# Level tokens of two images in the two partition halves, in a vision tower on one core

**Profiler page.** One profiled execution on the slowest core, in us unless ns is written; L12 is line 12 of the kernel. 1 busy time (PEld: TensorE's weight loads), 2 busy tenths in 40 slices (PEclk: granted clock), 3 DMA queues, 4 the chain that ended last, 5 costly groups with the idle time before them and its releaser, 6 DMA issues.

```text
span 328.0 us, 9233 instructions
## 1 busy us (share of the span) xinstructions
PE 294.6 (90%) x3404; PEld 237.8 (73%) x3404; DVE 194.1 (59%) x596; ACT 140.1 (43%) x324; POOL 138.3 (42%) x159
## 2 busy tenths in 40 slices
PE   8899898988989999999988999998769999999920
PEld 3884555676469999999877777774338899999920
DVE  6992545483834544442546888776847556555516
ACT  3232444543728666667343335440024445445500
POOL 4771100040283644322032566865054666765320
PEclk9999999999999999999999999999799999999985
DMA  6744999011179666620300000000038676777127
GB/s 184 143 115 148 419 402 329 0 44 54 36 236 290 209 194 184 194 85 26 99 0 2 4 23 14 13 15 29 9 103 276 215 205 173 212 209 200 38 82 241
DMA packets 23624, 44.72 MB, mean 136 GB/s; under 512 B 4980, under 2 KB 14328, under 8 KB 23592
## 3 DMA queue, kind: packets, MB, share of 16 engines
q1 hardware_dynamic: 16504, 34.27, 32.8%
q0 software_dynamic: 4160, 7.72, 8.7%
q10 hardware_dynamic: 2928, 2.29, 2.4%
HBM read 37.59 MB, written 6.69 MB: 135 GB/s over the span
## 4 chain that ended last, share of the span: by engine, by line
PE 64%; DVE 19%; DMA 9%; issue 4%; ACT 2%; POOL 1%; SPq 1%; DVEq 0%; POOLq 0%
PE ps L703 60%; PE ps L706 4%; DMA y_rows<-ys,did 2%; DMA xg<-xn_rows,gid 2%; DMA w2a<-in_low 2%; DVE w_space L1976 1%; DMA w_space<-in_w1a 1%; DMA w2a<-y_rows 1%; DVE stats L1610 1%; DVE ohr L1786 1%; DVE w_space L1530 1%; DVE w2a L1524 1%; DVE w_space L1973 1%; DVE mv L1612 1%; DVE H L2010 1%
## 5 line engine op out<-in xcount | busy, mean ns | idle before, releaser
L703 PE MATMUL ps<-xgT,w_space 64*128 64x128 f32 x1092 | 69.8, 276 | 1.5 <-DMA w_space<-in_w1a 0.8
L703 PEld LDWEIGHTS ps<-xgT,w_space 64*128 64x128 f32 x1092 | 65.0, 188 | 5.5 <-issue 2.9
L703 PE MATMUL ps<-w_space,hT 64*128 64x192 f32 x728 | 67.5, 329 | 0.5 <-DVE ys L1884 0.5
L703 PEld LDWEIGHTS ps<-w_space,hT 64*128 64x128 f32 x728 | 58.8, 188 | 0.9 <-issue 0.6
L635 POOL DMA_INDIRECT y_rows<-ys,did x36 | 36.3, 1010 | 51.9 <-DVE ys L1884 51.9
L626 POOL DMA_INDIRECT xg<-xn_rows,gid x38 | 36.9, 971 | 38.3 <-DVE did L1813 24.8
L703 PE MATMUL ps<-ones 128*128 128x512 bf16 x152 | 40.4, 411 | 1.2 <-DVE ones L1501 1.2
L602 POOL TENSOR_TENSOR rstd<-var_eps,mhalf 128x1 f32<-128x1 f32 (+1 forms) x28 | 16.6, 592 | 53.6 <-DVE var_eps L1616 53.4
L1867 DVE COPY xgT<-ps 128x256 f32<-128x256 f32 x38 | 16.1, 424 | 30.7 <-PE ps L706 24.8
L1385 ACT ACTIVATE w_space<-w2b 128x768 f32 x23 | 19.4, 844 | 28.5 <-PE ps L703 20.3
L1372 ACT ACTIVATE hT<-ps,b1a 128x128 f32<-128x128 f32 x90 | 24.9, 378 | 10.8 <-PE ps L703 10.8
(11 more groups left out here) (231 smaller groups left out, 468.6 us busy)
## 6 DMA issues: line engine op xcount, KB each, us to landing
w_space<-in_w1b SPq DMA_DIRECT2D x23, 384.0 KB
w_space<-in_w1a SPq DMA_DIRECT2D x15, 576.0 KB, 4.0
w2a<-in_w2a SPq DMA_DIRECT2D x8, 576.0 KB, 7.6
w2b<-in_w2b SPq DMA_DIRECT2D x8, 384.0 KB, 12.7
xn_rows<-xn SPq DMA_DIRECT2D x16, 96.0 KB, 1.6
region<-bn_rows ACTq DMA_DIRECT2D x2, 384.0 KB
b2a<-in_b2a SPq DMA_DIRECT2D x1, 768.0 KB, 13.2
y_rows<-ys SPq DMA_DIRECT2D x1, 768.0 KB, 11.4
```

The costliest lines, as they stand in the source:

```text
L703: return nc.tensor.matmul(o, l, r, start=start, stop=stop)
```

**Timings so far.**

| | before |
|---|---|
| median of 3 runs | 330.36 us (330.11 to 331.26) |
| the profiled execution | 329.89 us, span 328.0 us |
| TensorE matmul busy | 294.6 us (90% of the span) |
| VectorE busy | 194.1 us (59%) |
| ScalarE busy | 140.1 us (43%) |
| GpSimd busy | 138.3 us (42%) |
| chain that ended last, matmuls of L703 | 60% of the span |
| mean granted TensorE clock | 0.978 |

**Task.**

```python
def _level(x, idx, W, b, p, gp):
    Bsz, C, H, _ = x.shape
    h = H // p
    t = x.reshape(Bsz, C, h, p, h, p).transpose(0, 2, 4, 3, 5, 1).reshape(Bsz, h * h, p * p * C)
    t = t[:, idx]
    t = t.reshape(Bsz, h * h // gp, gp * p * p * C)
    return t @ W.T + b
...
outs = [_level(x, idx, W, b, p, GP) for idx, W, b, p in Ws]
n_tokens = outs[0].shape[1]
outs = [outs[0]] + [_interp_linear(o, n_tokens) for o in outs[1:]]
y = jnp.concatenate(outs, axis=-1)
return y @ Wf.T + bf
```

**Patch.** Images 2r and 2r + 1 take the lower and the upper half of the partitions: the level products are issued once per half, each with its own output half, and weights and biases are stored twice, once per half. The folded products of two images go to two neighbouring banks and are evicted by one instruction. The first fusions issue the token products of two images next to each other and then the two interpolations. The second-half token product moves ahead of the first input transposes, and the first fusion of second halves ahead of the first qkv matmul. Fillers are placed anew.

```diff
--- before.py
+++ after.py
@@ -67,7 +67,7 @@
 XW = D + E
 
 Y3_BANKS = (1, 0, 7, 6)
-Z_BANKS = (7, 2, 3, 6)
+Z_BANKS = (6, 2)
 PARTS = [(0, (0, 1)), (0, (2, 3)), (1, (0, 1, 2, 3))]
 PAIRS = [u for t in range(HALF) for u in (t, t + HALF)]
 
@@ -235,10 +235,11 @@
         w0t = first(48, EMBED)
         w1t = first(DH, 2 * EMBED)
         w2t = first(DH, 8 * EMBED)
-        tb = first(EMBED, 3)
-        wft = first(EMBED, 3 * D)
-        y0t = first(EMBED, 2 * 512)
-        y12t = first(EMBED, IMAGES * (L1 + L2))
+        tb = first(P, 3)
+        wft = first(P, 3 * D)
+        y0t = first(P, 2 * P)
+        y0t_second = first(EMBED, 512)
+        y12t = first(P, 2 * (L1 + L2))
         zz = first(L1 + L2 + 1, IMAGES * D)
         BC = 4 * D // P
         bn = first(P, 5 * BC)
@@ -752,19 +753,41 @@
                 last.then_inc(pe_t, 1)
 
             def level0_tokens(part, bk):
-                n, images = PARTS[part]
-                lo, size = images[0] * P, len(images) * P
-                pe.wait_ge(tok_copied, (2, 3, 5)[part])
-                mm(bank(bk, EMBED, size, lo), w0t, t0[:, n * 512 + lo:n * 512 + lo + size]).then_inc(pe_y, 1)
-
-            def fused(n, b, bk, part):
-
-                pe.wait_ge(level_copied, 4 + b + 2 if n == 0 else 4 + IMAGES + 1)
-                for i in (b, b + 1):
-                    o = bank(bk, P, D, (i - b) * D)
-                    mm(o, y0t[:, n * 512 + i * P:n * 512 + (i + 1) * P], wft[:, 0:D], True, False)
-                    last = mm(o, cst[0:L1 + L2 + 1, C_A + n * P:C_A + (n + 1) * P], zz[:, i * D:(i + 1) * D],
-                              False, True)
+
+                pe.wait_ge(tok_copied, 2 + part)
+                for h in range(2):
+                    i = 2 * part + h
+                    last = mm(ps[h * EMBED:(h + 1) * EMBED, bk, part * P:(part + 1) * P], w0t, t0[:, i * P:(i + 1) * P])
+                last.then_inc(pe_y, 1)
+
+            def level0_second():
+
+                pe.wait_ge(h_copied, 1)
+                pe.wait_ge(tok_copied, 5)
+                mm(bank(7, EMBED), w0t, t0[:, 512:]).then_inc(pe_y, 1)
+
+            def from_levels(n, i, o):
+
+                return mm(o, cst[0:L1 + L2 + 1, C_A + n * P:C_A + (n + 1) * P], zz[:, i * D:(i + 1) * D], False, True)
+
+            def fused_side_by_side(r):
+
+                pe.wait_ge(level_copied, 4 + r)
+                for h in range(2):
+                    half = slice(h * EMBED, (h + 1) * EMBED)
+                    mm(bank(Z_BANKS[r] + h, P, D), y0t[half, r * P:(r + 1) * P], wft[half, 0:D], True, False)
+                for h in range(2):
+                    last = from_levels(0, 2 * r + h, bank(Z_BANKS[r] + h, P, D))
+                last.then_inc(pe_h, 1)
+
+            def fused_second(r):
+
+                pe.wait_ge(level_copied, 6)
+                for h in range(2):
+                    o = bank(7, P, D, h * D)
+                    i = 2 * r + h
+                    mm(o, y0t_second[:, i * P:(i + 1) * P], wft[0:EMBED, 0:D], True, False)
+                    last = from_levels(1, i, o)
                 last.then_inc(pe_h, 1)
 
             def xtr(t, n, at, ready=xn_ready):
@@ -807,47 +830,54 @@
             pick(5, 0, 2)
             pe.wait_ge(tokw_in, 96)
             level0_tokens(0, 3)
-            level0_tokens(1, 6)
+            level0_tokens(1, 3)
             for j in range(2):
-                mm(bank(2, EMBED, IMAGES * L1), w1t[:, j * EMBED:(j + 1) * EMBED],
-                   t1.rearrange("p (b j n) -> p j b n", b=IMAGES, j=2)[:, j], j == 0, j == 1)
+                for h in range(2):
+                    mm(ps[h * EMBED:(h + 1) * EMBED, 2, 0:2 * L1].rearrange("p (r n) -> p r n", r=2),
+                       w1t[:, j * EMBED:(j + 1) * EMBED],
+                       t1.rearrange("p (r h j n) -> p h j r n", r=2, h=2, j=2)[:, h, j], j == 0, j == 1)
             pe.wait_ge(tok_copied, 4)
             for j in range(8):
-                last = mm(bank(2, EMBED, IMAGES * L2, IMAGES * L1), w2t[:, j * EMBED:(j + 1) * EMBED],
-                          t2.rearrange("p (b j n) -> p j b n", b=IMAGES, j=8)[:, j], j == 0, j == 7)
+                for h in range(2):
+                    last = mm(ps[h * EMBED:(h + 1) * EMBED, 2, 2 * L1:2 * L1 + 2 * L2].rearrange("p (r n) -> p r n", r=2),
+                              w2t[:, j * EMBED:(j + 1) * EMBED],
+                              t2.rearrange("p (r h j n) -> p h j r n", r=2, h=2, j=8)[:, h, j], j == 0, j == 7)
             last.then_inc(pe_y, 1)
             pick(5, 2, 4)
             pe.wait_ge(picked, GROUPS - 1)
 
-            pe.wait_ge(level_copied, 4)
-            for b in range(IMAGES):
-                mm(ps[0:L1, Z_BANKS[b], 0:D], y12t[:, b * L1:(b + 1) * L1], wft[:, D:2 * D])
-                mm(ps[L1:L1 + L2, Z_BANKS[b], 0:D], y12t[:, IMAGES * L1 + b * L2:IMAGES * L1 + (b + 1) * L2],
-                   wft[:, 2 * D:3 * D]).then_inc(pe_y, 1)
-                filler(1, 0)
-            fused(0, 0, 7, 0)
-            filler(3, 0)
-            fused(0, 2, 6, 1)
-            level0_transposed(2, 2)
+            pe.wait_ge(level_copied, 3)
+            for r in range(2):
+                for h in range(2):
+                    half = slice(h * EMBED, (h + 1) * EMBED)
+                    mm(ps[0:L1, Z_BANKS[r] + h, 0:D], y12t[half, r * L1:(r + 1) * L1], wft[half, D:2 * D])
+                    last = mm(ps[L1:L1 + L2, Z_BANKS[r] + h, 0:D], y12t[half, 2 * L1 + r * L2:2 * L1 + (r + 1) * L2],
+                              wft[half, 2 * D:3 * D])
+                last.then_inc(pe_y, 1)
+            filler(2, 0)
+            fused_side_by_side(0)
+            fused_side_by_side(1)
+            filler(2, 0)
+            level0_transposed(2, 4)
             filler(6, 0)
+            level0_second()
+            filler(2, 0)
             pe.wait_ge(consts_ready, 4)
             pe.wait_ge(bnw_ready, 2)
 
             xtr(0, 0, 0)
             xtr(1, 1, 1)
-            pe.wait_ge(tok_copied, 5)
+            fused_second(0)
+            pe.wait_ge(h_copied, 2)
             qkv(0)
-            level0_tokens(2, 7)
             xtr(2, 2, 2)
             qkv(1)
-            pe.wait_ge(h_copied, 2)
             qtr(0)
-            fused(1, 0, 7, 2)
             xtr(3, 3, 3)
             qkv(2)
             qtr(1)
             pe.wait_ge(h_copied, 3)
-            fused(1, 2, 7, 2)
+            fused_second(1)
             qkv(3)
             qtr(2)
             filler(2, 0)
@@ -1262,19 +1292,20 @@
                 act.activation(t0[:, n * 512 + lo:n * 512 + lo + size], bank(bk, 48, size, lo), ACT.Copy
                                ).then_inc(tok_copied, 1)
 
-            def level0_bias(part, bk):
-                n, images = PARTS[part]
-                lo, size = images[0] * P, len(images) * P
-                act.wait_ge(pe_y, (1, 2, 4 + IMAGES)[part])
-                act.activation(y0t[:, n * 512 + lo:n * 512 + lo + size], bank(bk, EMBED, size, lo), ACT.Identity,
-                               bias=tb[:, 0:1]).then_inc(level_copied, 1)
-
-            def fused_copy(n, b, bk):
+            def level0_bias(n, bk):
+
+                act.wait_ge(pe_y, (2, 6)[n])
+                if n == 0:
+                    act.activation(y0t, bank(bk, P, 2 * P), ACT.Identity, bias=tb[:, 0:1]).then_inc(level_copied, 1)
+                else:
+                    act.activation(y0t_second, bank(bk, EMBED), ACT.Identity, bias=tb[0:EMBED, 0:1]).then_inc(level_copied, 1)
+
+            def fused_copy(n, b):
 
                 t = n * HALF + b
                 act.wait_ge(pe_h, t // 2 + 1)
-                act.activation(H[:, t:t + 2, :], bank(bk, P, 2 * D).rearrange("p (t n) -> p t n", t=2), ACT.Copy
-                               ).then_inc(h_copied, 1)
+                src = bank(7, P, 2 * D).rearrange("p (t n) -> p t n", t=2) if n else ps[:, Z_BANKS[b // 2]:Z_BANKS[b // 2] + 2, 0:D]
+                act.activation(H[:, t:t + 2, :], src, ACT.Copy).then_inc(h_copied, 1)
 
             def xt0(t):
                 act.wait_ge(pe_xt, t + 1)
@@ -1295,28 +1326,26 @@
             act.wait_ge(pe_t, 4)
             act.activation(t2, bank(7, DH), ACT.Copy).then_inc(tok_copied, 1)
             level0_bias(0, 3)
-            level0_bias(1, 6)
             act.wait_ge(pe_y, 3)
-            N1 = IMAGES * L1
-            act.activation(y12t[:, 0:N1], bank(2, EMBED, N1), ACT.Identity, bias=tb[:, 1:2]).then_inc(level_copied, 1)
-            act.activation(y12t[:, N1:], bank(2, EMBED, IMAGES * L2, N1), ACT.Identity, bias=tb[:, 2:3]
-                           ).then_inc(level_copied, 1)
-            for b in range(IMAGES):
-                act.wait_ge(pe_y, 3 + b + 1)
-                act.activation(zz[0:L1 + L2, b * D:(b + 1) * D], ps[0:L1 + L2, Z_BANKS[b], 0:D], ACT.Copy
-                               ).then_inc(level_copied, 1)
-            fused_copy(0, 0, 7)
-            fused_copy(0, 2, 6)
-            level0_copy(2, 2)
+            N1 = 2 * L1
```

(19 more changed lines are left out.)

**Outcome.** Run time went down by 1.1%.

The changed kernel took 326.53 us (median of four executions, 325.80 to 328.64), the kernel before 330.57 us in the same comparison: a ratio of 0.9885, 95% interval 0.9851 to 0.9918. It is faster by about 4.0 us, where 2.2 us had been forecast; the median lies 0.07 us under the low end of the range given. Ratios here leave out executions that ran slow as a whole, the medians do not, and the profiles of two experiments (the fillers alone, and the second half put back) are of such an execution.

The account below looks back on a forecast made before the run. The prediction took TensorE's queue to bound the changed stretch; its terms, -2.2 + 2.7 - 3.1 + 0.4 = -2.2 us, gave 328.2 us, range 326.6 to 329.9.

Parts of the forecast that it names:

- TensorE bounds the stretch, and fewer evictions alone buy nothing: From 21.14 to 35.87 us TensorE's queue sets the time; ScalarE's evictions wait for it, so fewer alone gain nothing.
- Folded products and first fusions, from 9.6 to 7.4 us: From 26.10 to 35.69 us: products 3.6 us, fusions 1.7 us a pair, two fillers 0.4 us; minus 2.2 us.
- Ahead of the first qkv 2.7 us more, behind it 3.1 us less: Second-half token product and fusion move ahead of the first qkv, plus 2.7 us, and leave the later loop, minus 3.1 us.
- The levels would cost 0.4 us more: Level products, 22.06 to 25.07 us: twice the matmuls at half width, third level's sixteen not halving in time; plus 0.4 us.
- Nothing later absorbs it: After the rebuilt stretch: the whole minus 2.2 us is kept, since the next stage starts from the same queue.
- The strongest slow case: Column-split level matmuls run serially at double cost, plus 3 us, and the longer queue before qkv isn't given back: 331.8 us.

**Why the prediction was right in its direction and short by half.**

The main cause: TensorE's queue set the pace from the level tokens to the qkv matmuls, and the change took 4.25 us out of it (32.85 to 28.60 us from the first level product to the fifth qkv). That agrees with the measured gain of 4.0 us, 330.57 to 326.53 us. In that stretch each part was undone by itself. With the first fusions one image at a time the stretch grew by 1.42 us, with the old fillers by 1.40, with the level products one output half after the other by 0.73; the second-half work put back behind the first qkv cost 0.97 us by the part of its trace that ran at full clock. These are 4.52 us; the four more fillers that the change put ahead of the first qkv took about 0.4 of them back, an estimate from the 0.97 and the net 0.57 (3.08 less 2.51) by which that part of the queue got shorter.

- *TensorE bounds the stretch, and fewer evictions alone buy nothing:* right. With four evictions split in two again the stretch took 28.61 us.
- *Folded products and first fusions, from 9.6 to 7.4 us:* right in its mechanism, too small: 6.78 us were measured. The eight folded products took 3.58 us, forecast 3.6. The first fusions of two images were put at 1.7 us and took 1.34 (2.67 for all four). Two products in different row halves share one 0.53 us step (29.98 to 30.51), and two interpolations in a row take 0.85, where each of these matmuls took 0.52 by itself before. The Trainium skill's page "TensorEngine Tiling (Array Packing)", section "Key Properties", says that changing the tiling mode drains TensorE, while different tiles can load weights and multiply in parallel. By that rule the old order, which changed operand height at every matmul, lost twice; the trace agrees, with 2.09 us for two images in that order and 1.38 and 1.29 side by side, but no run shows the drain by itself.
- *Ahead of the first qkv 2.7 us more, behind it 3.1 us less:* right; 2.51 and 3.08 were measured. The move gains because TensorE had waited there, 0.91 us for ScalarE's copies and 0.36 us for VectorE, and both waits are filled.
- *The levels would cost 0.4 us more, since there are twice the matmuls at half the width and the sixteen narrow ones should not halve in time:* this is the term that failed. They cost 0.86 us less, 2.08 in place of 2.94 us, and that is 1.26 of the 2.05 us by which the sum was short; folded products and fusions are 0.62 of the rest. The overlap was counted for row halves, where the qkv matmuls showed it, and put at nothing for output halves, of which the trace before had no pair of equal shape. Products in different output halves do run beside each other. All of the gain is in the first two levels, which went from 1.00 and 0.92 us to 0.58 and 0.49. The narrow products of the third level only broke even, sixteen in 1.01 us against eight of twice their width in 1.02, and the fear was right for them in a row: issued one output half after the other they took 1.72 us.
- *Nothing later absorbs it:* right up to the expert network, which began 33.43 us behind the fifth qkv against 33.15. Beyond that single executions differ by more than the forecast's error (spans of 323.9 to 326.7 us): the profiled one lost 1.0 us to a wait behind its first scattered write.
- *The strongest slow case, column-split products one after another at double cost, 331.8 us:* no run showed it; even in the worse order the levels took 2.80 us, less than before. Its time does not follow from its own terms: with 3 us more for the levels and nothing given back behind the first qkv the sum is -2.2 + 2.7 + 3.0 = +3.5 us, or 333.9 us.

**What to carry to other kernels.**

Where TensorE's queue is the pace, order it so that neighbours use different row or output halves and so that one operand shape follows itself; the same fusion matmuls in another order were worth 1.4 us here, the same level products 0.7 us. Look for a wait on a copy and put independent TensorE work into it. Count fillers as work wherever the queue around them has no waits, but look at the granted clock of every execution once they are gone.

**What the runs showed of the hardware that was not expected.**

- Two float32 products with the same input partitions but different output halves overlap: sixteen products of 32 columns took 1.01 us from start to start alternating between halves and 1.72 us with eight of a half in a row.
- They need not be neighbours in the queue. With two products of 128 columns of one half in a row and then two of the other, the matmuls still started two at a time, 0.01 us apart, and a level took the 0.49 us that it took alternating (the second; the first 0.59 against 0.58). With eight in a row only the last four of the sixteen records overlapped with the other half's. So matmuls of the second half started ahead of matmuls of the first that stand before them in the queue.
- The granted clock can fall with TensorE busy without a break. In two of the six traces without fillers among the folded products (the old fillers removed from the kernel before, and the second half put back) it went to 0.50, the 1.2 GHz level, at 29.5 us, behind 3.6 us of narrow products (64 rows, outputs of 64 and 16 partitions), and lasted 10 to 17 us; in the other four, the changed kernel's among them, it stayed at 1.00. The changed kernel's folded products:

```profile
25.87:29.45 3.58, 3.58 (x18) 1.19 (x17) 1.91 (x2) 0.49 (x1) 0.94 (x1) 1.00 0.26 27
```

  The two traces with fillers there show no fall in this stretch. The mean clocks of whole executions point the same way, without saying where it fell: 0.967 or less in 14 of the 47 recorded executions without those fillers, in none of the 44 with them. What decides it is open, and that the fillers prevent it is not shown.
